# Two chunks to one running maximum, from chunk 9 of the first stage on

**Trace summary.** How to read it: one execution, slowest core, us unless ns; L and a number is a source line. 1 busy time by engine, 2 the same in 40 slices (tenths; PEclk the granted TensorE clock), 3 DMA queues, 4 the chain that set the end, 5 groups by cost and what they waited for, 6 DMA issues and landing times.

```text
span 664.3 us, 11840 instructions; the slowest of 8 cores (661.6 to 664.3 us)
## 1 busy us (share of the span) xinstructions
PE 639.7 (96%) x4421; PEld 614.5 (92%) x4421; DVE 526.2 (79%) x930; ACT 409.9 (62%) x604; POOL 397.4 (60%) x171
## 2 busy tenths in 40 slices
PE   1999999999999999999999999999999999999995
PEld 0899999899999999999999999999999999989995
DVE  5799998999978567666756667767776888889997
ACT  4556666666674765656646555675657634776663
POOL 1588999899985555563626355553624551028875
PEclk9999999999999999999999999999999999999998
DMA  8955455666455387365575646547585342499985
GB/s 244 296 143 148 137 159 152 175 154 162 151 158 158 106 269 217 136 185 202 159 238 161 199 130 180 188 141 238 159 277 160 79 160 84 107 312 266 336 328 198
DMA packets 69848, 123.74 MB, mean 186 GB/s; under 512 B 3664, under 2 KB 60384, under 8 KB 66336
## 3 DMA queue, kind: packets, MB, share of 16 engines
q1 hardware_dynamic: 67952, 120.77, 59.1%
q10 hardware_dynamic: 1840, 2.22, 1.3%
HBM read 96.70 MB, written 26.28 MB: 185 GB/s over the span
## 4 chain that ended last, share of the span: by engine, by line
PE 94%; DVE 2%; issue 1%; DMA 1%; ACT 1%; SPq 0%; DVEq 0%; ACTq 0%
PE psum L1684 62%; PE psum L1602 17%; PE psum L1607 8%; PE psum L1635 2%; PE psum L1555 1%; DMA early_rows<-in_x_rows 1%; PE psum L1764 1%; PE psum L1583 1%; PE psum L1574 1%; PE psum L1788 1%; DVE block_parts L911 0%; DVE out L888 0%; ACT p_hi L1516 0%; DVE fused L903 0%; SPq L557 0%
## 5 line engine op out<-in xcount | busy, mean ns | idle before, releaser
L1164 POOL TENSOR_TENSOR key_lo<-load_ring,key_hi 128x1024 fp32r<-128x1024 f32 (+1 forms) x57 | 108.3, 1916 | 150.7 <-ACT key_hi L1307 150.7
L1684 PE MATMUL psum<-vq_hi,key_hi 128*128 128x258 f32 x380 | 108.1, 284 | 0.4 <-DVE out L888 0.4
L1684 PE MATMUL psum<-vq_lo,key_hi 128*128 128x258 f32 x380 | 106.7, 281 | 0.0
L1684 PE MATMUL psum<-vq_hi,key_lo 128*128 128x258 f32 x380 | 106.6, 280 | 0.0
L822 DVE TENSOR_TENSOR load_ring<-load_ring,psum 128x1024 f32<-128x1024 f32 (+1 forms) x60 | 62.2, 1039 | 41.9 <-PE psum L1635 41.6
L1684 PE MATMUL psum<-o_hi,g_hi 128*128 128x320 f32 x304 | 94.5, 311 | 0.0
L1684 PE MATMUL psum<-o_lo,g_hi 128*128 128x320 f32 x304 | 94.3, 310 | 0.0
L1684 PE MATMUL psum<-o_hi,g_lo 128*128 128x320 f32 x304 | 94.2, 310 | 0.0
L888 DVE SCALAR_TENSOR_TENSOR out<-psum,attn_inv,out 128x256 f32<-128x256 f32 x200 | 87.6, 480 | 3.7 <-DVE attn_inv L884 0.2
L1170 POOL TENSOR_TENSOR o_lo<-out,o_hi 128x1280 fp32r<-128x1280 f32 x19 | 67.8, 3569 | 24.7 <-ACT o_hi L1318 24.7
L1307 ACT ACTIVATE key_hi<-load_ring 128x1024 fp32r<-128x1024 f32 (+1 forms) x57 | 51.6, 916 | 49.0 <-PE psum L1684 49.0
(11 more groups left out here) (248 smaller groups left out, 1804.1 us busy)
## 6 DMA issues: line engine op xcount, KB each, us to landing
out<-in_x_pos SPq DMA_DIRECT2D x20, 1280.0 KB, 8.0
load_ring<-in_x_keys SPq DMA_DIRECT2D x20, 1280.0 KB, 8.3
y_scratch<-y_out SPq DMA_DIRECT2D x20, 640.0 KB, 5.9
out<-result SPq DMA_DIRECT2D x19, 640.0 KB, 8.1
load_ring<-in_x_rows SPq DMA_DIRECT2D x8, 1280.0 KB, 8.6
late_rows<-in_x_rows SPq DMA_DIRECT2D x4, 1280.0 KB, 8.5
last_rows<-in_x_rows SPq DMA_DIRECT2D x4, 1280.0 KB, 8.6
more_y<-y_scratch SPq DMA_DIRECT2D x4, 1280.0 KB, 11.4
```

What stands on the lines that cost most here:

```text
L1164: pool.tensor_tensor(piece_of(by_place(key_lo_of(s)), n), piece_of(slot4(s % 2), n), piece_of(by_place(key_hi_of(s)), n).bitcast(F32), ALU ...
L1684: last = pe.matmul(dst, a, x, start=(i == 0 and a is a_hi and x is x_hi), stop=(i == len(pairs_) - 1 and a is a_lo))
```

**Timings so far.**

| | us |
|---|---|
| median of 3 runs | 667.24 |
| lowest and highest | 666.92, 688.87 |
| the profiled execution's own time | 666.55 |
| its span, slowest core | 664.3 |
| spans of the 8 cores | 661.6 to 664.3 |
| TensorE matmul busy | 639.7 (96%) |
| VectorE busy | 526.2 (79%) |
| ScalarE busy | 409.9 (62%) |
| GpSimd busy | 397.4 (60%) |
| a load of a chunk's rows, issue to landing, median | 8.5 to 8.6 |

**Computes.**

```python
# x: (4, 256, 160, 160) float32; layer 0, for each image
v = x.reshape(B, C, N)                       # C = 256 channels, N = 25600 positions
key_sm = softmax(v, axis=1)                  # over the channels
q_sm = softmax(v, axis=2)                    # over the positions
vq = einsum('bcn,bdn->bcd', v, q_sm)         # 256 x 256, the sum over positions
out = einsum('bcn,bcd->bnd', key_sm, vq)
y = conv1x1(gamma * out + x, conv_w) + conv_b
# layer 1: Haar transform of y, 1x1 convolution, norm, relu, spatial and channel gates,
# 1x1 convolution, norm, relu, inverse Haar transform, + y
```

**Change tried.** The chunks fall into groups: 0 to 8 one by one, then (9, 10), (11, 12), (13, 14), (15, 16), (17, 18), and 19 alone. A group has one running maximum, one turn, one spreading, one accumulator and one merge, 15 of each where there were 20. In a pair `run_maxima` goes over nine pairs of tiles before the fold, in two parts. The next pair's maximum is turned after tile 1 and spread after tile 4 of the chunk just before it (for the first pair: 3 and 6). The subtraction, the exponentials, the splits, the products and the key maxima stay one for each chunk.

```diff
+PAIRS_FROM = 9
+GROUPS = [(s,) for s in range(PAIRS_FROM)] + [(s, s + 1) for s in range(PAIRS_FROM, S - 1, 2)] + [(S - 1,)]
+GROUP_OF = {s: g for g, chunks in enumerate(GROUPS) for s in chunks}
+PAIR_TURN_AT, PAIR_SPREAD_AT = 1, 4
 WEIGHT_ORDER = (0, 2, 1, 3)
 BIAS = len(WEIGHT_ORDER)
 EARLY_WEIGHTS = 2
-KEY_MAXIMA_AT = {**{s: (s,) for s in range(9)}, 9: (9, 10), **{s: (s + 1,) for s in range(10, S - 2)}}
...
+        def bank_of(g):
+            return chunk_bank[(len(GROUPS) - g) % 2]
...
-            def run_maxima(s, first=1, end=RUN - 1):
+            def run_maxima(g, first=1, end=None):
                 pair = run_bank.rearrange("p (r c) -> p r c", c=C)
-                dve.wait_ge(run_begun, s + 1)
-                for n in range(first, end):
+                chunks = GROUPS[g]
+                dve.wait_ge(run_begun, g + 1)
+                for k in range(first, end or RUN * len(chunks) - 1):
+                    s, n = chunks[k // RUN], k % RUN
                     if s:
                         dve.wait_ge(rows_loaded[s % SLOTS], 16 * row_fills(s))
                     else:
                         dve.wait_ge(first_rows_loaded[min(n, len(FIRST_LOADS) - 1)], 16)
-                    dve.wait_ge(run_steps, s * RUN + n - 1)
+                    dve.wait_ge(run_steps, chunks[0] * RUN + k - 1)
                     dve.tensor_tensor(pair, x_rows_of(s, 2 * n, 2 * n + 2), pair, ALU.max).then_inc(run_steps, 1)
 
-            def fold_run(s):
+            def fold_run(g):
+                s = GROUPS[g][-1]
                 even, odd = (run_bank[:, r * C:(r + 1) * C] for r in range(2))
                 last = [x_rows_of(s, r, r + 1).rearrange("p a c -> p (a c)") for r in (TILES - 2, TILES - 1)]
 
-                dve.wait_ge(turned, s)
+                dve.wait_ge(turned, g)
...
-            for s in range(S - 2):
+            for s in range(PAIRS_FROM - 3):
                 maxima(s + 2)
-                if s + 3 < S:
-                    run_maxima(s + 3)
+                run_maxima(s + 3, 1, RUN if s + 3 == PAIRS_FROM else None)
+                if s + 3 < PAIRS_FROM:
                     fold_run(s + 3)
                 if s in PRODUCT_AT and PRODUCT_AT[s] != BIAS:
                     low_weights(PRODUCT_AT[s])
                 help_shift(s + 2)
                 merge(s)
-                for n in KEY_MAXIMA_AT[s]:
-                    key_maxima(n)
-                if s == GROUP_AT + 1:
+                key_maxima(s)
+
+
+            s = PAIRS_FROM - 3
+            maxima(s + 2)
+            run_maxima(PAIRS_FROM, 1, RUN)
+            help_shift(s + 2)
+            merge(s)
+            key_maxima(s)
+            key_maxima(s + 1)
+            run_maxima(PAIRS_FROM, RUN)
+            fold_run(PAIRS_FROM)
+            merge(s + 1)
+            for g in range(PAIRS_FROM, len(GROUPS) - 1):
+                first, second = GROUPS[g]
+                maxima(g)
+                if first - 2 in PRODUCT_AT and PRODUCT_AT[first - 2] != BIAS:
+                    low_weights(PRODUCT_AT[first - 2])
+                run_maxima(g + 1, 1, min(RUN * len(GROUPS[g + 1]) - 1, RUN))
+                help_shift(first)
+                key_maxima(first - 1)
+                if first - 1 in PRODUCT_AT and PRODUCT_AT[first - 1] != BIAS:
+                    low_weights(PRODUCT_AT[first - 1])
+                help_shift(second)
+                key_maxima(first)
+                if len(GROUPS[g + 1]) > 1:
+                    run_maxima(g + 1, RUN)
+                fold_run(g + 1)
+                merge(g - 1)
+                if first == GROUP_AT + 1:
                     low_key_maxima(0)
-            merge(S - 2)
+            maxima(len(GROUPS) - 1)
+            help_shift(S - 1)
+            key_maxima(S - 2)
+            merge(len(GROUPS) - 2)
             for s in range(2):
                 for n in range(PIECES):
                     shift_keys(s, n)
-            merge(S - 1)
-
-
-            dve.wait_ge(merged, CT * S)
+            merge(len(GROUPS) - 1)
...
-            def scales(s):
-                act.wait_ge(m_row_done, s + 1)
-
-                act.wait_ge(shifted, max(0, s - 1))
-                act.activation(m_row[s % 2][:], m_bank[:, 0:C], ACT.Copy).then_inc(m_row_ready, 1)
+            def scales(g):
+                act.wait_ge(m_row_done, g + 1)
+
+                act.wait_ge(shifted, GROUPS[g - 2][-1] + 1 if g >= 2 else 0)
+                act.activation(m_row[g % 2][:], m_bank[:, 0:C], ACT.Copy).then_inc(m_row_ready, 1)
                 for t in range(CT):
-                    m_before, m = (chan_max[:, n % SLOTS, t:t + 1] for n in (s - 1, s))
-                    act.activation(rescale[:, s % SLOTS, t:t + 1], m, ACT.Exp, bias=m_before, scale=-1.0).then_inc(
+                    m_before, m = (chan_max[:, n % SLOTS, t:t + 1] for n in (g - 1, g))
+                    act.activation(rescale[:, g % SLOTS, t:t + 1], m, ACT.Exp, bias=m_before, scale=-1.0).then_inc(
                         rescale_ready, 1)
...
-                if s + 3 < S:
+                if s + 3 < PAIRS_FROM:
                     begin_run(s + 3)
+                elif s + 3 == PAIRS_FROM:
+                    begin_run(PAIRS_FROM)
...
-                if s + 2 < S:
-                    scales(s + 2)
+                if s + 2 < S and s + 2 == GROUPS[GROUP_OF[s + 2]][0]:
+                    g = GROUP_OF[s + 2]
+                    if PAIRS_FROM <= g < len(GROUPS) - 1:
+                        begin_run(g + 1)
+                    scales(g)
...
-            def spread_m(s):
-                pe.wait_ge(chan_max_ready, s + 1)
-
-                pe.wait_ge(m_row_ready, s)
+            def spread_m(g):
+                s = GROUPS[g][0]
+                pe.wait_ge(chan_max_ready, g + 1)
+
+                pe.wait_ge(m_row_ready, g)
                 pe.wait_ge(helped, helps(s - 1))
                 for t in range(CT):
                     last = pe.transpose(m_bank[:, t * P:(t + 1) * P],
-                                        chan_max[:, s % SLOTS, t:t + 1].broadcast_to([P, P]), ident[:])
+                                        chan_max[:, g % SLOTS, t:t + 1].broadcast_to([P, P]), ident[:])
                 last.then_inc(m_row_done, 1)
...
             def product_tiles(s, first, end):
+                g = GROUP_OF[s]
                 for r in range(first, end):
+                    begin = r == 0 and s == GROUPS[g][0]
+                    stop = r == TILES - 1 and s == GROUPS[g][-1]
...
-                pe.wait_ge(merged, CT * max(0, s - 1))
+                pe.wait_ge(merged, CT * max(0, GROUP_OF[s] - 1))
                 if s < S - 1:
-                    events = MAXIMA_AT.get(s, ((3, spread_m, s + 1), (7, turn_maxima, s + 2)))
+                    if s in MAXIMA_AT:
+                        events = MAXIMA_AT[s]
+                    else:
+                        events = [(3, spread_m, s + 1)] if s + 1 < PAIRS_FROM else []
+                        if s + 2 < PAIRS_FROM:
+                            events.append((7, turn_maxima, s + 2))
+                        if s + 1 >= PAIRS_FROM and s + 1 == GROUPS[GROUP_OF[s + 1]][0]:
+                            at = 2 * (s + 1 == PAIRS_FROM)
+                            events = [(PAIR_TURN_AT + at, turn_maxima, GROUP_OF[s + 1]),
+                                      (PAIR_SPREAD_AT + at, spread_m, GROUP_OF[s + 1])]
                     pe.wait_ge(expo_ready, expo_parts(s) - 1 if s else 1)
                     first = 0
                     for at, event, n in events:
                         product_tiles(s, first, at)
-                        if n < S:
-                            event(n)
+                        event(n)
```

More of the change, by code:

```diff
@@ L764, in fold_run, with maxima @@
                 dve.tensor_tensor(run_max[:], odd, run_max[:], ALU.max).then_inc(run_folded, 1)
[L766 to L770, removed]
+            def maxima(g):
+                dve.wait_ge(turned, g + 1)
+                dve.wait_ge(before_kept, g)
+                dve.tensor_reduce(chan_max[:, g % SLOTS, :], turned_view[:, :, 0:P + 1], AX.X, ALU.max).then_inc(
                     chan_max_ready, 1)
             def help_shift(s):
-                dve.wait_ge(m_row_ready, s + 1)
+                dve.wait_ge(m_row_ready, GROUP_OF[s] + 1)
                 dve.wait_ge(product_done, max(0, s - EXPOS + 1))
@@ L796, in low_key_maxima, with merge @@
                                   key_maxT[0:GJ, g, :].bitcast(F32), ALU.subtract).then_inc(key_maxT_ready, 1)
[L799 to L802, removed]
+            def merge(g):
+                dve.wait_ge(rescale_ready, CT * (g + 1))
+                dve.wait_ge(product_done, GROUPS[g][-1] + 1)
+                dve.wait_ge(merged, CT * g)
                 for t in range(CT):
-                    chunk = chunk_bank[s % 2][t][:, 0:C + 1]
-                    dve.scalar_tensor_tensor(out=vqT[:, t, :] if s < S - 1 else chunk, in0=vqT[:, t, :],
```

(47 more changed lines are left out.)

**Effect.** New time over old: 1.0064, so slower.

The changed kernel takes 671.51 us (median of 10 runs, 670.22 to 687.74) against 667.45 us for the kernel before (10 runs on the same chip). The ratio is 1.0064, with a 95% interval of 1.0053 to 1.0075. Between the medians that is 4.1 us, or 0.6%, slower. The profiled execution took 670.22 us. The nine experiments fell on three other chips, where TensorE had less of its clock, in the kernel before too: 0.83 to 0.98 as means over a core's span in its runs there, against 0.996 to 0.998 in its profiled execution here; so their waits are read from the traces and their times decide nothing.

The account below looks back on a forecast made before the run. TensorE was taken to bound the first stage, with VectorE nearly as full. About 2.1 us from fewer transposes and 0.4 us from waits that go made 2.5 us saved, giving 664.8 us, range 662.6 to 667.3.

Parts of the forecast that it names:

- The saving: On TensorE in the first stage, five turns and five spreads fewer, at 0.43 us for each turn with its spread: 2.1 us.
- the forecast of 2.5 us with the waits: TensorE's total gain: 2.1 us from the transposes and about 0.4 us from waits that go, none given back later.
- The round: VectorE's work for a pair of chunks: 16.0 us against 17.0, or 16.4 with overlaps off; TensorE's pair 16.8, less waits.
- No new steady wait is due: First stage, pairs of chunks: VectorE's round stays just under TensorE's, so TensorE gets no new steady wait.
- The way to the other side: Reduction or low part about 1 us late in each of five pairs: 5 us, less 2.5 gained, near 669.7 us.
- the prediction's later spread: Spread after tile 4 instead of 3, 0.43 us, delays the first chunk's shift, exponential and split; ScalarE's path loses about 0.6.

**Why the prediction was wrong.**

The prediction was 664.8 us, with a range of 662.6 to 667.3; the kernel takes 671.5. The main cause: at the first two turns of pairs VectorE's fold comes later than TensorE needs it, so TensorE stands 2.5 us in chunk 8 and 1.4 us in chunk 10. After the first wait its clock falls to half on six of eight cores, after the second on three, 1.7 us for each fall. On core 5 this adds up: 2.5 and 1.4 us of waiting and one fall of 1.7, less 2.1 gained, make 3.5 us, and its span grew by 3.5.

**The saving was right.** Five turns and five spreads fewer were put at 2.1 us. Chunks 9 and 11 to 18, which have no long wait, take 75.88 us on core 5 instead of 78.00, 2.12 us less. They hold four turns and five spreads fewer, and a few tenths of waits that went, so that the forecast of 2.5 us with the waits was a little high; the fifth turn went ahead of chunk 8, which begins 0.17 us earlier. Nothing of it was lost behind the stage: of the 3.95 us that core 5 loses between the begins of chunks 8 and 19, 3.5 are left in its span (664.3 to 667.8).

**The round was right.** VectorE's work for a pair of chunks was put at 16.0 to 16.4 us and its round measures 16.4, under TensorE's 16.6. From chunk 11 on the waits at the turns are 0.2 us at most.

**"No new steady wait is due" was taken for "no wait".** This is the step that failed. It compared how long the two engines' rounds are and left out where in the round each result is due. Before, the folded maximum was turned after tile 7 of a chunk, 6.2 us after its begin, and the fold was ready 2.5 us after the begin (read in chunk 8), so there were 3.7 us in hand. The change moves the turn to tile 1 (tile 3 for the first pair), 0.9 and 2.6 us after the begin, and so takes 5.3 and 3.5 us away. In chunk 8 it also puts a second key maximum of 2.73 us ahead of the fold: the fold ends 5.2 us after the begin, and TensorE stands 2.5 us. In chunk 10 the fold ends 2.5 us after the begin, and TensorE stands 1.4 us. From then on VectorE's shorter round keeps it close enough.

Runs bear this out for the first wait: with that key maximum behind the fold it was gone on all eight cores of each of three chips, while the unchanged order had it on all eight cores of the one of these chips where it was run, 1.7 us at a granted clock of 0.88 to 0.90 and 0.7 at 0.81 instead of 2.5.

For the second wait the cause is shown only in part: with that move, the shift of chunk 9 also put ahead of the next pair's steps and 2.4 us of key maxima left out, no wait was left. But in the kernel as measured VectorE also stood idle for 1.4 to 2.5 us ahead of this second fold, waiting for ScalarE's high part of a product of weights, as its new order puts the low part ahead of the fold and no longer behind it. By the trace that would account for nearly all of the 1.4 us, and no run moved it alone; in the orders that were run with the shift of chunk 9 put first this idle time was gone and a second wait of 0.5 to 1.4 us was still there, so VectorE's load can make such a wait too. Those runs were on chips that granted less clock, so they show which instruction holds which wait, and not what the kernel would take at full clock without them.

**The clock was not thought of.** The sum has no term for it. After the wait of 2.5 us the windows show a granted clock of 0.50 of full on those six cores, and twelve matmuls take 4.2 to 4.3 us instead of 2.6. On cores 3 and 4 the same wait was followed by no fall, and their chunk 8 takes 12.96 us instead of 14.65: 1.7 us. Cores 1, 2 and 7 had a second fall after the wait of only 1.4 us in chunk 10. The metric goes by the slowest of eight cores. In every execution of the changed kernel that took under 673 us, the slowest core had a mean granted clock of 0.991 to 0.993 over its span, against 0.994 for the cores with one fall in the profiled execution and 0.996 for those with none, which points to two falls. What decides whether a fall follows is not shown: the wait in chunk 8 was 2.5 us on all eight cores and the clock fell on six of them.

**The way to the other side was named but mis-sized.** The prediction gave 669.7 us for about 1 us of lateness at each of five pairs, with the three tiles between turn and spread taken as 1.3 us. Three tiles, which are twelve matmuls together, take 2.6 us (and one tile 0.87 us, where the prediction's later spread was given 0.43). The lateness was not spread over five pairs: it was 2.5 and 1.4 us at the first two, and then nearly nothing, and the falls of the clock came on top. That its 669.7 us lie near the measured 671.5 is luck. The first turn alone would have told it, from the timeline of before: two key maxima, the running maximum and the fold laid behind each other end after the tile at which the turn now stands.

**A second cause stood behind the first.** The next pair's first four steps on VectorE come ahead of the shift of chunk 9. With the wait in chunk 8 taken away they made TensorE wait 0.4 to 1.7 us at the begin of chunk 9, over the cores of three chips, and with the order turned round as well that wait was gone. In the changed kernel as measured TensorE has no wait there, as it is late itself.

**What to carry to other kernels.**

When a change batches work of one engine for another that runs at the same pace, two checks are needed: that the round still fits, and, at each point where a result is handed over, how long after the begin of the round it is ready and when it is now due. The transition from the old grouping to the new one needs its own check, since it is there that work has to be pulled ahead and that an order of instructions is written by hand: there, an engine whose round fits can still stand idle for another engine's result that the new order asks for too early (VectorE here, 1.4 to 2.5 us). And the clock after a wait is to be read with the wait: here 2.5 us of waiting in a stream of matmuls cost 4.2 us on six of eight cores, 1.7 of it through the clock of 0.50 after it, and 2.5 us on the other two.

**What the runs showed of the hardware.**

A wait of 1.4 us was followed by a fall of the clock on three of eight cores (all three had had one before, after the wait of 2.5 us), and a wait of 2.5 us by none on two of eight; each of the nine falls cost 1.6 to 1.7 us. On the chips of the experiments the kernel before itself took 702 to 740 us (medians). In the traces of the other kernels beside it TensorE's granted clock between 60 and 84 us was 0.81 to 0.96, with 0.81 on all four cores of one die at two of the three chips, where the kernels before and after the change had 1.00 on all eight cores of the first chip. TensorE was busy for all 24 us of this stretch on the cores with 0.81, and on all eight cores of the changed kernel with 1.00 too, so its busy time alone does not tell which clock a core is granted; what does is not shown.
